# Gate logits of a token-routed layer taken from eight extra columns beside the output projection

### What is the reference?

```python
def layer(x, ctx, ...):                       # x, ctx: (8, 128, 128), float32
    q, k, v = layernorm(x) @ W_q, ctx @ W_k, ctx @ W_v + b_v      # 16 heads of 8
    scores = einsum('bihd,bjhd->bhij', q, k) / sqrt(8)
    scores = where((j < i) | (i == 0) & (j == 0), scores, -inf)
    x = x + (softmax(scores) @ v) @ W_o + b_o
    z = layernorm(x)
    gate_logits = z @ Wg + bg                                     # 8 experts
    gate = softmax(gate_logits); pick = argmax(gate)
    h = silu(z @ W1[pick] + b1[pick])                             # 128 -> 512
    return x + (h @ W2[pick] + b2[pick]) * gate[pick]
```

### What does the change do?

The gate logits of a block are no longer taken from its normalised rows. With the centred gate weights C (Wg less its mean over the rows, made by a matmul with the constant `centre`), the logits are rstd2 * (attn @ (Wo C) + x @ C + bo @ C) + bg. The product Wo C is stored in eight columns beside Wo, so the output projection writes 136 columns instead of 128. The parts of x and bo are made once for all blocks, from the turned normalised input times its standard deviation, by two matmul groups ahead of attention, copies on ScalarE and three operations on GpSimd at unit 3. Per block the steps xn2, xn2tr, xn2T and gate go; lgu is new, and lg multiplies by rstd2. The integer index of the maximum is compared with an integer row, so the step index goes, and rank waits for the one-hot and the previous block's running sum. STAGES and LATE are laid out anew.

```diff
@@ -51,15 +51,10 @@
 
 STAGES = (
 
-    ("gate", 16), ("nmtr", -4), ("nmT", -4), ("x2", 12), ("place", 20), ("stats", 12),
-    ("weight", 20), ("slot", 20), ("aggr", 12), ("var", 12),
-
-    ("osb", 5), ("attr", 9), ("attT", 9), ("lg", 17), ("max", 17), ("nmg", 17), ("which", 17),
-    ("pow", 13), ("scatter", 21),
-
-    ("otr", 6), ("wo", 10), ("gexp", 18), ("index", 18), ("xn2", 14), ("column", 18), ("running", 18),
-
-    ("nmp1", -5), ("rden", 7), ("att", 7), ("xn2tr", 15), ("rank", 19), ("xn2T", 15),
+    ("place", 20), ("x2", 12), ("stats", 12), ("lgu", 12), ("weight", 20), ("slot", 20), ("aggr", 12), ("var", 12), ("nmtr", -4),
+    ("nmT", -4), ("osb", 5), ("attr", 9), ("attT", 9), ("pow", 13), ("otr", 6), ("wo", 10), ("lg", 14), ("max", 14),
+    ("nmg", 14), ("which", 14), ("gexp", 15), ("column", 15), ("running", 15), ("rank", 19), ("scatter", 21), ("nmp1", -5), ("rden", 7),
+    ("att", 7),
 )
 
...
@@ -78,19 +73,16 @@
 
 
 LATE = [(step.split(":")[0], int(step.split(":")[1])) for step in """
-    scores:24 attr:4 exp:24 gate:2 pv:22 x2:3 exp:25 place:1 stats:3 nmtr:7 scores:26 slot:1 sel:24 attT:4
-    aggr:3 weight:1 pv:23 nmT:7 var:3 exp:26 lg:2 sel:25 max:2 wo:4 osb:5 which:2 nmg:2 index:2 x2:4
-    sel:26 column:2 exp:27 stats:4 pv:24 running:2 aggr:4 gexp:2 var:4 pv:25 sel:27 weight:2 otr:5 scatter:1
-    scores:28 rden:5 exp:28 pv:26 att:5 pv:27 exp:29 pow:3 scores:30 sel:28 xn2:3 osb:6 attr:5
-    xn2tr:3 sel:29 exp:30 rank:2 pv:28 place:2 exp:31 slot:2 otr:6 sel:30 attT:5 pv:29 xn2T:3 rden:6 sel:31 wo:5
-    att:6 pv:30 x2:5 pow:4 gate:3 attr:6 stats:5 pv:31 lg:3 aggr:5 scatter:2 attT:6 max:3 xn2:4 wo:6 which:3 osb:7
-    var:5 index:3 xn2tr:4 nmg:3 x2:6 column:3 pow:5 xn2T:4 stats:6 gexp:3 otr:7 running:3 aggr:6 xn2:5 gate:4 rank:3
-    weight:3 rden:7 xn2tr:5 var:6 att:7 pow:6 lg:4 place:3 attr:7 max:4 xn2T:5 slot:3 which:4 nmg:4 scatter:3 attT:7
-    gate:5 index:4 xn2:6 gexp:4 wo:7 lg:5 column:4 xn2tr:6 max:5 weight:4 x2:7 which:5 xn2T:6 stats:7 running:4
-    gate:6 aggr:7 index:5 rank:4 var:7 column:5 pow:7 place:4 running:5 slot:4 nmg:5 lg:6 rank:5 scatter:4 gexp:5
-    xn2:7 max:6 weight:5 place:5 xn2tr:7 which:6 slot:5 index:6 nmg:6 xn2T:7 column:6 scatter:5 gexp:6 running:6
-    gate:7 rank:6 lg:7 weight:6 max:7 place:6 which:7 nmg:7 index:7 slot:6 gexp:7 column:7 scatter:6 running:7
-    weight:7 rank:7 place:7 slot:7 scatter:7
+    x2:3 scores:24 lgu:3 stats:3 pv:22 place:1 exp:24 aggr:3 pv:23 slot:1 var:3 weight:1 weight:2 nmtr:7 exp:25 attr:4
+    rank:2 sel:24 place:2 osb:5 scores:26 slot:2 sel:25 nmT:7 pv:24 attT:4 exp:26 pow:3 otr:5 pv:25 exp:27 sel:26 lg:3
+    rden:5 wo:4 max:3 att:5 scores:28 sel:27 x2:4 lgu:4 pv:26 stats:4 exp:28 which:3 attr:5 scatter:1 aggr:4 pv:27
+    column:3 var:4 exp:29 running:3 nmg:3 rank:3 osb:6 place:3 scores:30 slot:3 sel:28 attT:5 otr:6 gexp:3 exp:30 wo:5
+    sel:29 weight:3 pv:28 rden:6 exp:31 x2:5 sel:30 att:6 pv:29 stats:5 attr:6 lgu:5 aggr:5 sel:31 pv:30 attT:6 var:5
+    wo:6 pow:4 pv:31 x2:6 lgu:6 scatter:2 osb:7 lg:4 stats:6 max:4 aggr:6 which:4 otr:7 nmg:4 column:4 gexp:4 var:6
+    running:4 pow:5 rank:4 rden:7 weight:4 att:7 scatter:3 lg:5 attr:7 place:4 max:5 slot:4 attT:7 which:5 nmg:5
+    column:5 wo:7 gexp:5 running:5 pow:6 rank:5 x2:7 place:5 scatter:4 stats:7 lg:6 aggr:7 max:6 var:7 which:6 slot:5
+    weight:5 column:6 pow:7 lgu:7 running:6 nmg:6 rank:6 gexp:6 scatter:5 lg:7 place:6 max:7 slot:6 which:7 weight:6
+    column:7 nmg:7 running:7 gexp:7 scatter:6 rank:7 place:7 weight:7 slot:7 scatter:7
 """.split()]
 
 
...
+        wq_s, wk_s, wv_s = (sb(n, [P, D]) for n in ("wq_s", "wk_s", "wv_s"))
+        wo_g = sb("wo_g", [P, D + E])
         wg_s = sb("wg_s", [P, E])
+        centre, turned = sb("centre", [P, P]), sb("turned", [P, 2 * P])
+        wgc, gate0, sd = sb("wgc", [P, E]), sb("gate0", [P, 1 + B, E]), sb("sd", [P, B])
+        base, raw = sb("base", [P, B, E]), sb("raw", [P, B, E])
...
             nc.gpsimd.memset(maskS[0:1, :, 0:1], 0.0).then_inc(mask_ok, 1)
+            nc.gpsimd.tensor_scalar(centre[:, :], ident[:, :], 1.0 / D, None, ALU.subtract).then_inc(centre_ok, 1)
             clear_k(1)
             inverse_root(1)
...
+            def first_logits():
+
+                pool.wait_ge(rstd_ok, NC)
+                link(nc.gpsimd.tensor_tensor(sd[:, :], ve[:, :], rstd[:, :], ALU.mult))
+                pool.wait_ge(gate0_ok, 1)
+                link(nc.gpsimd.tensor_tensor(base[:, :, :], gate0[:, 1:1 + B, :], sd[:, :].unsqueeze(2).broadcast_to([P, B, E]), ALU.mult))
+                nc.gpsimd.tensor_tensor(base[:, :, :], base[:, :, :], gate0[:, 0:1, :].broadcast_to([P, B, E]), ALU.add).then_inc(base_ok, 1)
 
...
                 select(n)
+                if n == 3:
+                    first_logits()
...
+            act.wait_ge(turn_ok, 1)
+            nc.scalar.copy(turned[:, :], bOT[:, 0:2 * P])
+            nc.scalar.copy(wgc[:, :], bOT[:, 2 * P:2 * P + E]).then_inc(turned_ok, 1)
             seen = Counter()
+
+            def first_logits():
+
+                act.wait_ge(turn_ok, 2)
+                act.wait_ge(wo_in, 16)
+                nc.scalar.copy(wo_g[:, D:D + E], bOT[:, 2 * P + E:2 * P + 2 * E])
+                nc.scalar.copy(flat(gate0[:, :, :]), bOT[:, 2 * P + 2 * E:2 * P + (3 + B) * E]).then_inc(gate0_ok, 1)
 
...
-                if name == "xn2T":
-                    act.wait_ge(xn2tr_ok, b + 1)
-                    if shared(name, b):
-                        others((gate_ok, "gate"), (nmtr_ok, "nmtr"), (lg_ok, "lg"))
-                    if b >= 2:
-                        act.wait_ge(gate_ok, b - 1)
-                    nc.scalar.copy(xn2T[:, b % 2, :], rooms(b)[1][:, 0:P]).then_inc(xn2T_ok, 1)
...
                     probabilities(n)
+                if n == 0:
+                    first_logits()
...
+                if name == "lgu":
+
+                    dve.wait_ge(wo_ok, b + 1)
+                    if b == 0:
+                        dve.wait_ge(base_ok, 1)
+                    if shared(name, b):
+                        others((attr_ok, "attr"), (attT_ok, "attT"), (rank_ok, "rank"))
+                    nc.vector.tensor_tensor(raw[:, b, :], rooms(b)[:, P + D:P + D + E], base[:, b, :], ALU.add).then_inc(raw_ok, 1)
...
-                if name == "xn2":
+                if name == "lg":
+
                     dve.wait_ge(rstd2_ok, b + 1)
-                    if b >= 2:
-                        dve.wait_ge(xn2tr_ok, b - 1)
-                    nc.vector.tensor_scalar(xn2[:, b % 2, :], rows[:, b, 0:D], rows[:, b, R_M:R_M + 1], rows[:, b, R_S:R_S + 1],
-                                            ALU.subtract, ALU.mult).then_inc(xn2_ok, 1)
-                if name == "lg":
-
-                    dve.wait_ge(gate_ok, b + 1)
-                    if shared(name, b):
-                        others((nmtr_ok, "nmtr"), (nmT_ok, "nmT"), (xn2tr_ok, "xn2tr"), (xn2T_ok, "xn2T"))
-                    nc.vector.tensor_tensor(lg[:, b, :], rooms(b)[1][:, P:P + E], bg_s[:, :], ALU.add).then_inc(lg_ok, 1)
+                    dve.wait_ge(raw_ok, b + 1)
+                    nc.vector.scalar_tensor_tensor(lg[:, b, :], raw[:, b, :], rows[:, b, R_S:R_S + 1], bg_s[:, :], ALU.mult, ALU.add).then_inc(lg_ok, 1)
...
-                if name == "index":
-                    dve.wait_ge(dve_chain, at_count["which"])
-                    at_count[name] = mark(nc.vector.tensor_copy(topf[:, b:b + 1], topi[:, b, 0:1]))
                 if name == "column":
 
                     if b == 0:
                         dve.wait_ge(const_ok, 1)
-                    dve.wait_ge(dve_chain, at_count["index"])
-                    at_count[name] = mark(nc.vector.tensor_scalar(onehot[:, b, :], iota_e[:, :], topf[:, b:b + 1], None, ALU.is_equal))
+                    dve.wait_ge(dve_chain, at_count["which"])
+                    nc.vector.tensor_tensor(onehot[:, b, :], iota_u[:, :], topi[:, b, 0:1].broadcast_to([P, E]), ALU.is_equal).then_inc(onehot_ok, 1)
                 if name == "running":
-                    dve.wait_ge(dve_chain, at_count["column"])
-                    nc.vector.tensor_tensor(earlier[:, b + 1, :], earlier[:, b, :], onehot[:, b, :], ALU.add).then_inc(onehot_ok, 1)
+                    dve.wait_ge(onehot_ok, b + 1)
+                    nc.vector.tensor_tensor(earlier[:, b + 1, :], earlier[:, b, :], onehot[:, b, :], ALU.add).then_inc(earlier_ok, 1)
...
+            def first_turns():
+
+                pe.wait_ge(wo_in, 16)
+                pe.wait_ge(wg_in, 16)
+                pe.wait_ge(bias_in, 48)
+                pe.wait_ge(centre_ok, 1)
+                pe.wait_ge(rest_ok, 2 * NC - 2)
+                transpose(bOT[:, 0:P], wo_g[:, 0:D], ident[:, :])
+                transpose(bOT[:, P:2 * P], bo_s[:, :], ident[:, :])
+                mm(bOT[:, 2 * P:2 * P + E], centre[:, :], wg_s[:, :], start=True, stop=True).then_inc(turn_ok, 1)
+
+            def first_logits():
+
```

(80 more changed lines are left out.)

### Where does the old version spend its time?

One profiled execution on the slowest core, in us unless ns is written; L12 is line 12 of the kernel. 1 busy time (PEld: TensorE's weight loads), 2 busy tenths in 40 slices (PEclk: granted clock), 3 DMA queues, 4 the chain that ended last, 5 costly groups with the idle time before them and its releaser, 6 DMA issues.

```text
span 118.3 us, 3282 instructions
## 1 busy us (share of the span) xinstructions
PE 95.0 (80%) x1061; PEld 64.7 (55%) x1061; DVE 77.2 (65%) x311; ACT 56.8 (48%) x159; POOL 67.5 (57%) x138
## 2 busy tenths in 40 slices
PE   0497998588999998999978789555988999999800
PEld 0263644255455554656555556342337999999800
DVE  3456678878758677789888349988535566764510
ACT  2463453830753846465677554334105665747400
POOL 5398869600686666684788697466300246454560
PEclk9999999999999999999999999955589999999975
DMA  2936416333476784998999800001166777910010
GB/s 80 256 86 154 116 40 158 93 72 95 104 291 204 254 260 155 407 327 245 355 336 346 279 26 23 0 28 46 49 155 160 214 230 146 243 34 24 2 50 9
DMA packets 22689, 18.18 MB, mean 154 GB/s; under 512 B 2402, under 2 KB 19716, under 8 KB 22672
## 3 DMA queue, kind: packets, MB, share of 16 engines
q1 hardware_dynamic: 21040, 16.44, 46.7%
q0 software_dynamic: 640, 1.07, 2.7%
q10 hardware_dynamic: 992, 0.46, 1.5%
HBM read 9.36 MB, written 5.72 MB: 127 GB/s over the span
## 4 chain that ended last, share of the span: by engine, by line
PE 50%; DVE 24%; issue 7%; POOL 6%; ACT 4%; DMA 3%; ACTq 2%; DVEq 0%; POOLq 0%
PE bank L1107 10%; PE bank L1117 8%; DVE nmx L690 8%; PE bank L965 5%; PE bank L949 5%; PE bank L972 5%; PE bank L953 4%; DMA wk_s<-in_L_xattn_W_k_dram 3%; PE bank L1040 2%; PE bank L932 2%; POOL pt L463 2%; DVE xn L741 1%; PE bank L1005 1%; PE bank L1008 1%; PE bank L1057 1%
## 5 line engine op out<-in xcount | busy, mean ns | idle before, releaser
L463 POOL TENSOR_SCALAR_AFFINE_SELECT pt<-pt 128x512 f32<-128x512 f32 x32 | 20.2, 630 | 15.3 <-ACT pt L575 15.0
L575 ACT ACTIVATE pt<-bank 128x512 f32<-128x512 f32 x32 | 18.4, 597 | 17.4 <-PE bank L1008 17.4
L690 DVE TENSOR_REDUCE nmx<-bank 128x4 f32<-128x512 f32 x32 | 21.3, 686 | 7.3 <-PE bank L953 7.3
L493 POOL DMA_INDIRECT out_dram<-work_room,gt x12 | 11.8, 984 | 19.3 <-DVE work_room L864 19.0
L627 ACT ACTIVATE work_room<-bank,b1t 128x128 f32<-128x128 f32 x48 | 13.7, 368 | 14.4 <-PE bank L1107 14.4
L949 PE MATMUL bank<-maskS,identb 128*128 128x512 bf16 x32 | 11.0, 384 | 3.6 <-DVE nmx L690 3.6
L965 PE MATMUL bank<-pt,vaug 128*32 128x128 f32 x256 | 13.1, 284 | 0.6 <-ACT osb L588 0.5
L479 POOL DMA_INDIRECT rows_out<-rows,slot x8 | 8.2, 1024 | 4.2 <-issue 1.8
L972 PE MATMUL bank<-maskS,identb 128*128 128x512 bf16 x31 | 10.3, 487 | 0.1
L1005 PE MATMUL bank<-nmT,select_h 64*128 64x128 bf16 x128 | 8.9, 217 | 0.6 <-ACT pt L575 0.6
L1107 PE MATMUL bank<-xsT,w1t 128*128 128x128 f32 x64 | 8.6, 277 | 1.0 <-DVE xsT L853 1.0
(11 more groups left out here) (137 smaller groups left out, 209.5 us busy)
## 6 DMA issues: line engine op xcount, KB each, us to landing
rows_out<-work_room SPq DMA_DIRECT2D x8, 528.0 KB, 4.3
w1t<-in_L_ffn_W_dram SPq DMA_DIRECT2D x8, 256.0 KB, 5.6
w2t<-in_L_ffn_W_dram SPq DMA_DIRECT2D x8, 256.0 KB, 6.0
keys_room<-in_L_ffn_W_dram SPq DMA_DIRECT2D x8, 256.0 KB, 3.7
keys_room<-kpart SPq DMA_DIRECT2D x24, 64.0 KB, 2.1
qst<-qpart SPq DMA_DIRECT2D x21, 64.0 KB, 2.0
xt<-in_x_dram SPq DMA_DIRECT2D x4, 128.0 KB, 3.5
b2t<-in_L_ffn_b_dram SPq DMA_DIRECT2D x1, 512.0 KB
```

What stands on the lines that cost most here:

```text
L463: link(nc.gpsimd.affine_select(out=pt[:, n % 4, :, :], in_=pt[:, n % 4, :, :], compare_op=ALU.is_gt, fill=0.0, base=0, pattern=[[0, G], [1 ...
L493: nc.gpsimd.indirect_dma_start(out=od, out_offset=bass.IndirectOffsetOnAxis(ap=gt[:, t, R_ID:R_ID + 1].bitcast(U32), axis=0), in_=fin[:, t ...
L575: nc.scalar.activation(flat(pt[:, n % 4, :, :]), bT[n % 2][:, :], ACT.Exp, scale=SCALE).then_inc(exp_ok, 1)
L690: nc.vector.tensor_reduce(nmx[:, b, g * G:(g + 1) * G], bS[u % 2][:, :].rearrange("p (h j) -> p h j", h=G), AX_X, ALU.max, negate=True).th ...
```

### How long did it take before?

| | |
|---|---|
| time, median of 3 runs | 120.28 us (120.07 to 121.43) |
| the profiled execution, its own time | 120.25 us |
| its span | 118.3 us |
| busy: PE / PE weight load / DVE / ACT / POOL | 95.0 / 64.7 / 77.2 / 56.8 / 67.5 us |
| mean granted TensorE clock | 0.939 |

### What was expected?

Attention was taken as bound by TensorE and its scores-to-VectorE-maximum loop, the experts' start by a chain of small steps. Terms -3.0 - 1.0 - 0.6 + 2.0 + 0.3 = -2.3 us gave 118.0 us, range 115.7 to 120.6.

### Faster or slower?

Change in run time: -1.5%.

| | before | changed |
|---|---|---|
| time, median of 4 runs | 120.31 us (120.07 to 121.43) | 118.81 us (118.33 to 119.06) |
| ratio | | 0.9845, 95% interval 0.9807 to 0.9884 |
| span of the profiled execution | 118.3 us | 116.6 us |
| busy: PE / PE weight load / DVE / ACT / POOL | 95.0 / 64.7 / 77.2 / 56.8 / 67.5 us | 91.7 / 63.6 / 73.9 / 55.2 / 69.1 us |

The changed kernel is 1.5 us faster. Every engine but GpSimd has less to do.

A forecast was written before the change was run, and what follows sets the result against it.

The forecast's parts named there:

- The early matmuls: Ahead of the first attention unit: ten fp32 matmuls, twenty passes, take 2.4 us, less 0.45 us of TensorE idle; +2.0 us.
- The centring constant and GpSimd's three operations: GpSimd's full opening stretch is delayed by the constant, and the three operations at unit 3 mostly hide; +0.3 us.
- The middle of attention: Units before the last ones: TensorE rid of two small matmul steps for a few blocks, VectorE of little work; -0.6 us.
- The last attention units: Block 3's xn2, 1.66 us late behind GpSimd, held in-order TensorE; the new order takes it out; -1.0 us.
- The tail: From the last projection to the last scatter, ahead of the experts: shorter chain and less VectorE work; together -3.0 us.
- The three gains: In the tail: four steps gone 1.86 us, index copy and rank's wait some 0.3, last projection sooner some 0.8.
- The rival that was named: Early matmuls cost 3 us, attention ends 4 us later, tail returns only 2.5: 121.8 us; slower by over 1%, 0.13.

### Why was the prediction right in sum and off in its parts?

**The main cause.** The change was forecast to give 2.3 us and gave 1.5 (120.31 to 118.81 us). It takes four steps out of the chain of every block, and what counts is the last block: between the end of its inverse root and its logits lay 1.89 us before, and 0.04 us after. Ten early matmuls pay for part of that, 1.52 us. The new order of work is needed for it too: with the steps gone and the old order kept, the kernel took 119.79 us. There 1.08 us still lay between root and logits, since VectorE worked off steps of other blocks first. The new order gives the other 1.0 us. By the traces all of it lies behind attention, where the old order takes 14.75 us and the new one 13.48.

In the traces the gain is 1.70 us: +1.52 up to the first block's attention output, -0.58 from there to that of block 4, -0.28 from there to that of block 7, -2.30 from there to the first expert matmul, -0.06 behind it. A block's attention output is timed here by the start of ScalarE's copy of it.

**The early matmuls, forecast at +2.0 us: mechanism right, size 0.5 too high.** TensorE was held from 27.29 to 29.59 us, 2.30 us for twenty passes, and the copy of block 0 behind it moved by 1.52 us. The forecast counted 0.45 us of idle time there. But from 27.29 to 28.13 us TensorE had had a single 512-column matmul to do, whose partner waited for VectorE; behind the early matmuls both could run at once, so nearly all of these 0.84 us were free. That the delay passes to the end was shown: with eight of the ten made twice the kernel took 120.90 us, 2.1 us more for 1.79 us of added TensorE time.

**The centring constant and GpSimd's three operations, forecast at +0.3 us: no cost seen.** In both traces GpSimd's inverse root at 16.23 us waits 0.93 us for VectorE, so GpSimd had slack again by then. The three operations take 0.82 us, from 35.59 us on. The copy of block 0 moved no more than the score group behind the early matmuls did (1.52 and 1.53 us), and the stretch behind it became shorter.

**The middle of attention, forecast at -0.6 us: measured -0.58.** From the copy of block 0 to that of block 4 the kernel takes 22.01 us against 22.59. With the old order kept it is 22.03, and with the integer one-hot alone in the kernel before 22.59: so the gain comes from the four steps that are gone, and neither from the one-hot nor from the order.

**The last attention units, forecast at -1.0 us: right in sign, oversized.** From the copy of block 4 to that of block 7 the changed kernel takes 14.93 us against 15.21. The forecast took 1.0 us from an idle time of 1.66 us that VectorE had ahead of block 3's normalised rows (xn2), while GpSimd was late with their inverse root. It did go. But VectorE had taken its last row maximum at 60.27 us, so attention was held by xn2 mainly through TensorE, and TensorE had stood idle for it for 0.46 us. Timeline of the kernel before:

```profile
69.10 0.30 PE L1053 MATMUL bank<-ident,xn 128*128 128x128 f32 x1 [0.46 <-DVE xn L741]
```

The changed kernel's own trace also lost some 0.6 us here by chance. Two short VectorE steps took 0.65 and 0.63 us under GpSimd's masks. In the kernel without the scatter of block 1, the same program up to there, they took 0.16 us each, and the exponential of unit 26 started 0.62 us sooner. Three other traces with the four steps gone and that scatter ahead of the mask of unit 28, two in the new order and one in the old, take 14.32 to 14.33 us for the stretch, a gain of 0.9. How often a run is held up in this way isn't known. The scatter of block 1 costs another 0.3 us: without it the stretch took 14.01 us.

**The tail, forecast at -3.0 us: measured -2.3 us.** The terms, from the copy of the last attention output to the first expert matmul, 15.78 against 13.48 us:

| stretch | before | changed | difference |
|---|---|---|---|
| copy to the last block's residual | 3.88 | 3.24 | -0.64 |
| residual to its inverse root | 1.13 | 1.62 | +0.49 |
| inverse root to logits | 2.46 | 0.61 | -1.85 |
| logits to slot | 1.82 | 1.51 | -0.31 |
| slot to the last scatter | 1.11 | 1.26 | +0.15 |
| scatter to first expert matmul | 5.38 | 5.24 | -0.14 |

The three gains were forecast as 1.86, 0.3 and 0.8 us, and came as 1.85, 0.31 and 0.64. What was left out is GpSimd. From 72.53 us on it works off four inverse roots and six scatters without a gap worth the name: the root of the last block had its input at 77.56 us and started at 78.02, behind a scatter, and the last scatter stands behind two others. A faster VectorE chain only met this queue. Two runs bound it. With one more scatter put into the tail the kernel took 120.05 us, 1.2 us more, about what a scatter takes of GpSimd. With one taken out of the tail it took 118.21 us, 0.6 us less and with overlapping intervals (some 0.5 us between runs at like granted clock), not 1.3, since the root then waits 0.87 us for VectorE. So GpSimd's queue is the longer one by about 0.5 us, and just behind it stands the chain over VectorE and TensorE. A shorter VectorE chain alone was not tried; by the 0.46 us that the root stood ready it would give next to nothing.

**The rival that was named** (early matmuls at 3 us, attention 4 us later, 121.8 us) did not come. The early matmuls cost 1.5 us, and the copy of the last attention output came 0.66 us later, that delay included.

What stays open: how much of 1.5 us the integer one-hot gives. Put alone into the kernel before it gave 120.09 us in two runs beside 120.35, too few for an interval.

### What carries over to other kernels?

When a chain is shortened in the tail of a kernel, write down the queue of every other engine in that tail, GpSimd's scatters above all, and see which becomes the longest; here two chains met, and 0.7 of the 3.0 us that were forecast for the tail did not come. An idle time of one engine is not a price: look up how long the engine that bounds the stretch stood idle for it (here 0.46 us for 1.66). A milestone for comparing two orders of work must be a step whose place in the order is the same in both; the copy of block 5 had moved ahead of an exponential, and by it the middle of attention seemed to gain 1.75 us (29.37 to 27.62) and the last units to lose 0.89 (8.43 to 9.32). Work that is hoisted ahead of a loop must be priced in full on the engine that starts the loop: here 1.8 us more of small matmuls cost 2.1 us.

### What did the runs show of the hardware that was not expected?

**The granted clock fell in some runs while TensorE was busy.** In the traces of the kernel before and of the one with the integer one-hot alone TensorE had its full clock from 28 to 33 us. Of the six traced kernels with the early 8-column matmuls two kept it, the others had a mean of 0.73 to 0.86 there, although TensorE was busy for 4.9 of the 5 us. It was busy for 1.93 of the 2 us before the fall too, for the most part with the early matmuls. That these are the cause is likely, not shown: two traces without them are few. Both kinds occur with the same program up to that point, and the copy of block 0 then came at 36.82 to 36.92 us, not at 36.22. The Trainium skill ("TensorE: Matmul & The Clock Gate", What's actually happening) has two states of the array's clock, 1.2 and 2.4 GHz. The rows agree: in the kernel without the scatter of block 4, a run with the drop, the eight score matmuls from 32.59 us on stood 0.107 us apart in the mean, and those from 35.03 on 0.056. In that run the copy of block 4 was 0.68 us later than in the changed kernel and that of block 7 only 0.08; the difference went where the changed kernel's trace lost 0.6 us by stretched VectorE steps (below), so the pair says nothing of what reaches the end. The times suggest that much of it does: the changed kernel took 118.33 and 118.62 us in its runs with a mean granted clock of 0.962 and 0.958, and 119.0 and 119.06 at 0.948 and 0.950.

**Small VectorE operations were stretched while GpSimd masked.** Changed kernel, timeline of both engines:

```profile
61.75 0.66 POOL L471 TENSOR_SCALAR_AFFINE_SELECT pt<-pt 128x512 f32<-128x512 f32 x1
61.78 0.65 DVE L778 TENSOR_TENSOR onehot<-iota_u,topi 128x8 bf16<-128x8 uint32 x1
...
62.52 0.63 POOL L471 TENSOR_SCALAR_AFFINE_SELECT pt<-pt 128x512 f32<-128x512 f32 x1
62.55 0.63 DVE L722 CAST nmp<-nmx 128x16 bf16<-128x16 f32 x1
```

Both take about 0.16 us elsewhere (the one-hot at 77.80, 0.17; the cast at 23.13, 0.17), and here they end with GpSimd's mask. The Trainium skill ("SBUF — State Buffer", SBUF: two separate sides) says that the two engines share a port pair that one instruction holds whole. By that rule, the trace agrees for these two. Which step is held differs from run to run: in the kernel without the scatter of block 1 the one-hot also started 0.03 us behind a mask and took 0.16 us, and the addition behind it took 0.48. The stretch is not new, as the kernel before has an addition of 0.70 us at 59.66; but it now also hits the logits and the one-hot, which read two SBUF operands since the change. Four of the six traces with the change have a logits step of 0.59 or 0.60 us, where it takes 0.22.

**The gap ahead of a scatter depends on what went before it on GpSimd.** It was 0.66 us behind the memset that ends a mask, 0.2 us behind most inverse roots and 0.3 us behind another scatter. A scatter put among the masks thus costs 1.7 us of GpSimd, and 1.2 us among the roots.
